# One sequence's end in front of the weighing, the recurrence's sigmoid on ScalarE, its root on GpSimd, and outer products in pairs

## The chip, the cores and the metric

The kernel runs on the eight cores of one Trainium2 chip. The batch has 16 sequences of 256 positions with 128 channels, float32; each core takes two sequences and works alone, with its own copy of the weights. The metric is the device time of one execution, in microseconds, on the slowest core.

## What is computed

Each sequence goes through six residual layers: a small feed-forward, a gated recurrence with attention on top of it (the "mixer"), the feed-forward again, a mixture of experts with attention (the "experts"), a second gated recurrence (the "recurrence"), and the experts again.

```python
x = x + 0.5 * ffn(layernorm(x))
x = x + mixer(layernorm(x))
x = x + 0.5 * ffn(layernorm(x))
x = x + 0.5 * experts(layernorm(x))
x = x + recurrence(layernorm(x))
x = x + 0.5 * experts(layernorm(x))

def recurrence(x):            # 16 heads of 8 channels
    q, k, v = x @ Wq, x @ Wk, x @ Wv
    gk = log_sigmoid(x @ Wg1 @ Wg2 + bg2) / 16
    for t in range(256):
        S = exp(gk[t])[..., None] * S + k[t][..., None] * v[t][..., None, :]
        o[t] = einsum('hdv,hd->hv', S, q[t]) * 8 ** -0.5
    o = o * rsqrt(mean(o * o, axis=-1) + 1e-5) * g_norm_w
    g = x @ Wg
    return (o * g * sigmoid(g)) @ Wo

def experts(x):               # 8 heads, 8 experts a head
    # one expert a head and position by the gates; its value weights make the
    # values, causal attention weighs them, its output weights make the result
    ...
```

## The kernel before

A sequence lies in SBUF as two tiles of 128 positions by 128 channels. Every engine (TensorE, ScalarE, VectorE, GpSimd and the DMA queue) runs one instruction stream in order, and all waiting is by semaphores. The order within each stream is written out by hand: a stage is a generator that yields the point at which its next step is due, and a loop calls `until(point)` on it as it passes its own points. So a list such as `GLA_AT["vector"]` says between which instructions of the main loop each step of the recurrence stands, engine by engine.

The main loop is four runs of the experts: run 0 (first sequence), run 1 (second sequence), run 2 (first sequence, second experts layer), run 3 (second sequence, the same). A run has the points 1 to 8 (heads: scores, their maxima and exponentials), 9 to 16 (the probabilities of each head are turned, line 1143; the values of every expert are made, lines 1117 to 1119, and VectorE selects them, line 1281), 17 (the weighing, line 1156: values by probabilities), and 18 to 33 (16 "expert outputs", line 1170). Each output needs a "pick" on VectorE (line 1326: mask times weighed sums; three buffers), and before outputs 0 and 2 VectorE scales half of the weighed sums (line 1318) with coefficients that a DMA has spread.

Other work is woven in. Beside run 0 goes the end of the second sequence's mixer with the feed-forward behind it: `END_AT` (transposes line 869, reciprocal and product lines 901 and 904, transposes line 879, output product line 886, residual add line 910) and `FFN_AT` (statistics, normalisation, product line 354, residual add line 389). Beside run 1 goes the recurrence of the first sequence, beside run 2 that of the second (`GLA_AT`). In each of runs 0 to 2 the front of the next run follows in the same stretch of outputs (`FRONT_AT`): statistics (line 164), GpSimd's power for the reciprocal root of the variance (line 174), normalisation (line 183), the turn on TensorE (line 198), the gates and the projections. Beside run 3 there is nothing.

The recurrence: two outer products (line 465, 128x256 each, from PSUM) and two scans (line 476) for each of four chunks on VectorE; GpSimd multiplies the states by the queries in two halves (line 485, 128x1024); TensorE sums them over a head's channels (line 495); ScalarE copies the sums, TensorE turns them into rows (line 1407); ScalarE squares the rows (line 1454) and VectorE reduces them (line 1505). The reciprocal root is guessed on ScalarE (lines 207 and 208: logarithm and exponential) and refined by one Newton step on VectorE (lines 213 to 215); the normalising product follows (line 1510). The gate: ScalarE copies it and makes exp(-g) (lines 1447 and 1448), GpSimd adds one (line 1473) and multiplies the gate by the norm weights (line 1475), VectorE takes the reciprocal (line 1502), GpSimd multiplies the two (line 1480) and the normalised rows by them (line 1484). TensorE turns the product (line 1412) and makes the output (line 1417), which VectorE adds to the residual (line 1514).

`all_`, `mixer_`, `moe_` and `gla_` in the names of tiles are the stage that owns the buffer; buffers are shared, so that the weighed sums are called `mixer_probs`, the gate `mixer_qk`, and the picks `all_turned_place` and `moe_picked`.

Of the kernel before, what the change touches and what calls it, by code (L numbers as in the profile page):

```python
# [19 lines left out]
ALU = mybir.AluOpType  # L20
# [6 lines left out]
P = 128  # L27
# [35 lines left out]
GLA_AT = {"tensor": (3, 5, 6, 7, 8, 9, 11, 12, 14, 17, 18, 22, 23), "scalar": (3, 3, 5, 6, 6, 7, 12, 20, 20, 27, 30),  # L63
          "pool": (2, 8, 13, 13, 14, 14, 14), "vector": (0, 1, 6, 8, 10, 12, 13, 16, 20, 22, 24)}
# [12 lines left out]
END_AT = {"tensor": (115, 116, 117), "scalar": (116,), "vector": (115, 118)}  # L77
FFN_AT = {"tensor": (120, 121), "scalar": (120,), "pool": (118, 119), "vector": (118, 119, 124)}
FRONT_AT = {"tensor": (25, 26, 26, 27), "scalar": (31, 32, 32, 32), "pool": (20, 20), "vector": (25, 25, 30, 32, 33)}
# [377 lines left out]
def outer_and_scan(dve, s, v_bank, v_bias, n, chunk):  # L457

    if chunk == 0:
        dve.wait_ge(s.qkT_ready, n + 1)  # L460
    dve.wait_ge(s.v_ready, of(n, chunk + 1, D // 2))
    for e in (2 * chunk, 2 * chunk + 1):
        v = v_bank[:, (e % 2) * T:(e % 2 + 1) * T]
        if v_bias is None:
            ins = dve.tensor_tensor(s.kv[:, e, :], v, s.kT[:, n, :], ALU.mult)
        else:
            ins = dve.scalar_tensor_tensor(s.kv[:, e, :], v, v_bias[:, e:e + 1], s.kT[:, n, :], ALU.add, ALU.mult)
        ins.then_inc(s.kv_done, 1)
# [870 lines left out]
def gla_stage(nc, k):  # L1339
# [12 lines left out]
    s.guess = s.sb("guess", [P, TILES * H])  # L1352
    s.rs = s.sb("rs", [P, TILES * H])
    s.minus_bg = s.sb("minus_bg", [P, 1])
    (s.low_psum, s.low_ready, s.gate_psum, s.gate_exp_ready, s.gate_ready, s.one_added, s.sigmoid_ready, s.o_sq_ready,
     s.z_ready, s.guess_ready, s.on_ready, s.gated_ready, s.on_turned, s.onT_ready, s.out_ready, s.x_done, s.oT_ready,
     s.o_rows, s.bg_ready) = s.sems(
        "low_psum", "low_ready", "gate_psum", "gate_exp_ready", "gate_ready", "one_added", "sigmoid_ready", "o_sq_ready",
        "z_ready", "guess_ready", "on_ready", "gated_ready", "on_turned", "onT_ready", "out_ready", "x_done", "oT_ready",
# [61 lines left out]
def gla_scalar(act, chain, k, s, n, at):  # L1421
# [25 lines left out]
    act.activation(s.gate[:], x[:, 0:TILES * C], ACT.Copy)  # L1447
    act.activation(s.gate_exp[:], x[:, 0:TILES * C], ACT.Exp, scale=-1.0).then_inc(s.gate_exp_ready, 1)
# [7 lines left out]
    root_guess(act, chain, s, s.ms, n)  # L1456
    yield at[10]
# [4 lines left out]
def gla_pool(pool, k, s, n, at):  # L1462
# [10 lines left out]
    pool.tensor_scalar(s.gate_exp[:], s.gate_exp[:], 1.0, None, ALU.add).then_inc(s.one_added, 1)  # L1473

# [6 lines left out]
    yield at[6]  # L1481
    pool.wait_ge(s.on_ready, n + 1)
# [4 lines left out]
def gla_vector(dve, chain, k, s, n, at):  # L1487
# [20 lines left out]
    yield at[9]  # L1508
    refine_root(dve, chain, s, s.ms, n)
    dve.tensor_tensor(s.on[:].rearrange("p t (e h) -> p t e h", h=H), u[:, 0:TILES * C].rearrange("p (t e h) -> p t e h", e=D, h=H),  # L1510
                      s.rs[:].rearrange("p (t h) -> p t h", h=H).unsqueeze(2).broadcast_to([P, TILES, D, H]), ALU.mult).then_inc(s.on_ready, 1)
    yield at[10]
# [7 lines left out]
def build(nc, dram, shapes, out):  # L1520
    k = Stage(nc, None, "all")
    with ExitStack() as stack, nc.Block() as block:
# [29 lines left out]
        k.minus_half = k.sb("minus_half", [P, TILES])  # L1552
# [212 lines left out]
```

## Time and profile before

| | us |
|---|---|
| median of 3 runs | 297.28 (296.82 to 298.05) |
| the profiled execution | 296.38 |
| its span on the slowest core (core 1) | 294.6 |
| its span on the fastest core (core 0) | 290.0 |

| engine, slowest core | busy us | share of the span |
|---|---|---|
| TensorE (PE) | 262.6 | 89% |
| VectorE (DVE) | 213.0 | 72% |
| ScalarE (ACT) | 124.7 | 42% |
| GpSimd (POOL) | 56.9 | 19% |

Busy shares are means over stages with different limits. A matmul's end is modelled, and consecutive ones overlap, so TensorE's busy time is not its time at its peak. PEld is TensorE's loading of weights, which overlaps its matmuls. A row of the timeline gives the start, the duration (of all its merged instructions), the engine, the line, the operation, the tiles written and read, the count, and in brackets the idle time before it with what ended it.

### The profile page before, as it was taken

The numbers are of one execution on the slowest core, as the hardware profiler recorded it, in microseconds if no ns is written. First come the engines' busy times: TensorE is split into PE (matmuls) and PEld (weight loads), VectorE is DVE, ScalarE is ACT, GpSimd is POOL, SyncE is SP. The second block draws the span as 40 slices with busy tenths as digits, with TensorE's granted clock in tenths as the row PEclk, the third lists the DMA queues.
The fourth block names the chain that finished last, engine by engine and source line by source line (L and its number), as shares of the span: only waits on it lengthen the run. The fifth ranks groups of instructions, "written<-read, shape, count | busy, mean of one in ns | idle before, by whom it ended". The sixth has DMA issues, their size and how long they took to land.

```text
span 294.6 us, 5158 instructions; the slowest of 8 cores (290.0 to 294.6 us)
## 1 busy us (share of the span) xinstructions
PE 262.6 (89%) x1933; PEld 198.7 (67%) x1933; DVE 213.0 (72%) x532; ACT 124.7 (42%) x356; POOL 56.9 (19%) x57
## 2 busy tenths in 40 slices
PE   8878799998799998789999788799987969999896
PEld 6556576447655566789767457796764759867696
DVE  2648978938396547575869987579698966797683
ACT  2154365832578971013378411215971104377000
POOL 5222005991100000120000441200035121000000
PEclk9999999999999999699999999999998999999999
DMA  7994000000009320000191200005702000066200
GB/s 170 321 334 174 0 2 0 3 0 2 0 4 200 88 75 0 2 0 2 22 238 33 72 2 2 0 0 129 164 5 72 0 0 2 23 163 140 57 2 18
DMA packets 7433, 18.57 MB, mean 63 GB/s; under 512 B 944, under 2 KB 4464, under 8 KB 7152
## 3 DMA queue, kind: packets, MB, share of 16 engines
q1 hardware_dynamic: 7408, 18.24, 23.7%
q8 instruction: 15, 0.25, 0.4%
q14 instruction: 10, 0.08, 0.1%
HBM read 17.81 MB, written 0.43 MB: 62 GB/s over the span
## 4 chain that ended last, share of the span: by engine, by line
PE 51%; DVE 27%; issue 7%; POOL 6%; ACT 5%; DMA 3%; POOLq 0%; SPq 0%; DVEq 0%; ACTq 0%
PE bank L1170 14%; DVE all_states L476 5%; PE bank L191 4%; PE bank L1117 4%; PE bank L809 3%; DVE mixer_vaug L1281 3%; PE bank L1119 3%; PE bank L1118 3%; DVE all_turned_place L1326 2%; PE bank L793 2%; DVE all_norm L183 2%; POOL all_rstd L174 2%; PE bank L1102 2%; PE bank L1100 2%; POOL all_prod L485 2%
## 5 line engine op out<-in xcount | busy, mean ns | idle before, releaser
L1281 DVE COPY_PREDICATED mixer_vaug<-moe_onehot,bank 128x512 f32<-128x512 uint32 x64 | 45.1, 728 | 15.9 <-PE bank L1119 15.7
L1170 PE MATMUL bank<-all_pack_moe_o,all_turned_place 128*128 128x128 f32 x352 | 46.8, 283 | 4.3 <-DVE all_turned_place L1326 4.0
L1170 PEld LDWEIGHTS bank<-all_pack_moe_o,all_turned_place 128*128 128x128 f32 x352 | 43.4, 197 | 6.3 <-issue 3.5
L191 PE MATMUL bank<-all_clock_rows 128*128 128x256 bf16 x275 | 38.5, 288 | 1.1 <-POOL all_clock_rows L239 1.1
L1326 DVE TENSOR_TENSOR all_turned_place<-moe_masks,mixer_probs 128x512 f32<-128x512 bf16 x44 | 30.7, 716 | 12.1 <-PE bank L1170 11.9
L1117 PE MATMUL bank<-all_experts_high,moe_n_high 128*128 128x512 f32 x64 | 30.7, 480 | 4.2 <-DVE mixer_vaug L1281 4.1
L191 PEld LDWEIGHTS bank<-all_clock_rows 128*128 128x128 bf16 x275 | 26.8, 103 | 9.6 <-issue 2.9
L1214 ACT ACTIVATE mixer_probs<-mixer_probs,moe_minus_max 128x128 f32<-128x128 f32 x64 | 28.3, 444 | 5.9 <-DVE moe_minus_max L1293 5.8
L476 DVE TENSOR_TENSOR_SCAN all_states<-all_decay,all_states 128x256 f32<-128x256 f32 x32 | 27.5, 899 | 0.0
L1223 ACT ACTIVATE all_turned_place<-bank,moe_top_gate 128x256 f32<-128x256 f32 x64 | 23.2, 418 | 10.0 <-PE bank L1143 9.8
L174 POOL TENSOR_TENSOR all_rstd<-all_var_eps,all_minus_half 128x2 f32<-128x2 f32 x12 | 8.8, 731 | 90.9 <-DVE all_var_eps L169 90.7
L1119 PE MATMUL bank<-all_experts_high,moe_n_low 128*128 128x512 f32 x64 | 25.5, 398 | 0.0
L1118 PE MATMUL bank<-all_low_moe_v,moe_n_high 128*128 128x512 f32 x64 | 25.2, 394 | 0.0
L1170 PE MATMUL bank<-all_pack_moe_o,moe_picked 128*128 128x128 f32 x160 | 22.5, 286 | 1.7 <-DVE moe_picked L1326 1.4
L1170 PEld LDWEIGHTS bank<-all_pack_moe_o,moe_picked 128*128 128x128 f32 x160 | 20.3, 199 | 2.6 <-DVE moe_picked L1326 2.6
L1117 PEld LDWEIGHTS bank<-all_experts_high,moe_n_high 128*128 128x128 f32 x64 | 12.0, 188 | 13.2 <-DVE mixer_vaug L1281 9.9
L485 POOL TENSOR_TENSOR all_prod<-all_states,all_qT 128x1024 f32<-128x1024 f32 x6 | 14.2, 2373 | 30.3 <-DVE all_states L476 30.3
L1293 DVE CUSTOM_DVE_ANT_0 mixer_probs<-bank,all_pack_moe_masks 128x128 f32<-128x128 f32 x64 | 19.0, 355 | 1.0 <-PE bank L1102 0.6
L1326 DVE TENSOR_TENSOR moe_picked<-moe_masks,mixer_probs 128x512 f32<-128x512 bf16 x20 | 15.0, 751 | 2.3 <-PE bank L1170 1.6
L1143 PE MATMUL bank<-all_pack_ffn,mixer_probs 128*128 128x128 f32 x96 | 16.2, 278 | 0.2
L1143 PEld LDWEIGHTS bank<-all_pack_ffn,mixer_probs 128*128 128x128 f32 x96 | 11.4, 140 | 5.7 <-ACT all_turned_place L1223 2.7
L1119 PEld LDWEIGHTS bank<-all_experts_high,moe_n_low 128*128 128x128 f32 x64 | 12.1, 189 | 2.8
(212 smaller groups left out, 440.4 us busy)
## 6 DMA issues: line engine op xcount, KB each, us to landing
moe_masks<-masks_out SPq DMA_DIRECT2D x32, 256.0 KB, 6.2
all_pack_moe_v<-in_moe_v SPq DMA_DIRECT2D x1, 2048.0 KB, 16.7
all_pack_moe_o<-in_moe_o SPq DMA_DIRECT2D x1, 2048.0 KB, 22.4
moe_coefs<-coefs_out SPq DMA_DIRECT2D x8, 256.0 KB, 4.1
all_pack_mix_back<-in_mix_back SPq DMA_DIRECT2D x1, 640.0 KB, 8.9
all_pack_moe_front<-in_moe_front SPq DMA_DIRECT2D x1, 608.0 KB, 11.2
all_pack_mix_front<-in_mix_front SPq DMA_DIRECT2D x1, 581.5 KB, 7.0
all_pack_gla<-in_gla SPq DMA_DIRECT2D x1, 520.5 KB, 22.9
```

The source lines that it names most:

```text
L191: pe.matmul(k.bank[bank][:, T:2 * T], k.clock_rows[:, 0:P], k.clock_rows[:], start=fresh, stop=True, skip_group_check=True)
L476: dve.tensor_tensor_scan(s.M[:, e, :], s.decay[:, n, :], s.kv[:, e, :], 0.0, ALU.mult, ALU.add).then_inc(s.scan_done, 1)
L485: eng.tensor_tensor(s.prod[:, e, :], s.M[:, e, :], s.qT[:, n, :].unsqueeze(1).broadcast_to([P, D // 2, T]), ALU.mult).then_inc(s.prod_read ...
L1117: pe.matmul(out, high, k.experts_high[:, e, :], start=True, stop=False)
L1118: pe.matmul(out, high, k.experts_low[:, e, :], start=False, stop=False)
L1119: pe.matmul(out, low, k.experts_high[:, e, :], start=False, stop=True).then_inc(s.experts_ready, 1)
L1143: ins = pe.transpose(s_banks[h % 2][:, b * P:(b + 1) * P], s.probs[:, h, b * P:(b + 1) * P], w["ident"])
L1170: ins = pe.matmul(acc[:, t * C:(t + 1) * C], s.picked[g % 3][:, j, t * P:(t + 1) * P], w["moe_o"][:, p, e + j, :], start=(g == 0 and j == ...
L1214: ins = act.activation(s.probs[:, h, at], s.probs[:, h, at], ACT.Exp, scale=-1.0, bias=s.minus_max[:, h, t:t + 1], accum_out=s.sums[:, t * ...
L1223: ins = act.activation(s.probsT[:, h, at], s_banks[h % 2][:, at], ACT.Copy, scale=s.top_gate[:, t * EH + h:t * EH + h + 1])
L1281: dve.copy_predicated(s.values[:, t, :, :], s.onehot[:, t, :, e:e + 1].bitcast(U32).broadcast_to([P, EH, EK]), e_banks[j % 2][:, :].rearra ...
L1326: dve.tensor_tensor(s.picked[g % 3], s.masks[:, p, e:e + 2, :], s.oT[:, p, :].unsqueeze(1).broadcast_to([P, 2, T]), ALU.mult).then_inc(s.p ...
```

## The change

Four edits are made together. The end of the second sequence's mixer in run 0 is moved ahead by one point on every engine, so that its output product and residual add stand in front of the weighing, and the feed-forward's steps move with it. In the recurrence the sigmoid is made as exp(-log(1 + exp(-g))) by ScalarE, in place of GpSimd's addition and VectorE's reciprocal. The reciprocal root is one power on GpSimd (128x32), in place of ScalarE's guess and VectorE's Newton step. The two outer products of a chunk become one instruction of 128x512 where there is no bias (the recurrence; the mixer keeps two). The points of the recurrence's other steps, and those of the next run's front, are written anew.

```diff
-GLA_AT = {"tensor": (3, 5, 6, 7, 8, 9, 11, 12, 14, 17, 18, 22, 23), "scalar": (3, 3, 5, 6, 6, 7, 12, 20, 20, 27, 30),
-          "pool": (2, 8, 13, 13, 14, 14, 14), "vector": (0, 1, 6, 8, 10, 12, 13, 16, 20, 22, 24)}
+GLA_AT = {"tensor": (3, 5, 6, 7, 8, 9, 11, 12, 14, 16, 17, 22, 23), "scalar": (3, 3, 5, 6, 6, 7, 17, 17, 20, 27),
+          "pool": (2, 8, 13, 13, 17, 17, 20, 21), "vector": (0, 1, 6, 8, 10, 12, 13, 20, 21, 25)}
-END_AT = {"tensor": (115, 116, 117), "scalar": (116,), "vector": (115, 118)}
-FFN_AT = {"tensor": (120, 121), "scalar": (120,), "pool": (118, 119), "vector": (118, 119, 124)}
-FRONT_AT = {"tensor": (25, 26, 26, 27), "scalar": (31, 32, 32, 32), "pool": (20, 20), "vector": (25, 25, 30, 32, 33)}
+END_AT = {"tensor": (114, 115, 116), "scalar": (115,), "vector": (114, 116)}
+FFN_AT = {"tensor": (119, 120), "scalar": (119,), "pool": (116, 118), "vector": (116, 118, 123)}
+FRONT_AT = {"tensor": (26, 27, 27, 28), "scalar": (31, 32, 32, 32), "pool": (25, 25), "vector": (25, 26, 31, 32, 33)}
...
 def outer_and_scan(dve, s, v_bank, v_bias, n, chunk):
...
+    if v_bias is None:
+        dve.tensor_tensor(s.kv[:, 2 * chunk:2 * chunk + 2, :], v_bank[:, :].rearrange("p (e t) -> p e t", t=T),
+                          s.kT[:, n, :].unsqueeze(1).broadcast_to([P, 2, T]), ALU.mult).then_inc(s.kv_done, 2)
+    else:
+        for e in (2 * chunk, 2 * chunk + 1):
+            dve.scalar_tensor_tensor(s.kv[:, e, :], v_bank[:, (e % 2) * T:(e % 2 + 1) * T], v_bias[:, e:e + 1],
+                                     s.kT[:, n, :], ALU.add, ALU.mult).then_inc(s.kv_done, 1)
...
 def gla_scalar(act, chain, k, s, n, at):
...
     yield at[6]
     act.wait_ge(s.gate_psum, n + 1)
-    act.activation(s.gate[:], x[:, 0:TILES * C], ACT.Copy)
-    act.activation(s.gate_exp[:], x[:, 0:TILES * C], ACT.Exp, scale=-1.0).then_inc(s.gate_exp_ready, 1)
+    chain.link(act.activation(s.gate_exp[:], x[:, 0:TILES * C], ACT.Exp, scale=-1.0))
+    act.activation(s.gate[:], x[:, 0:TILES * C], ACT.Copy).then_inc(s.gate_exp_ready, 1)
+    chain.link(act.activation(s.gate_exp[:], s.gate_exp[:], ACT.Ln, bias=1.0))
+    act.activation(s.gate_exp[:], s.gate_exp[:], ACT.Exp, scale=-1.0).then_inc(s.sigmoid_ready, 1)
...
     yield at[9]
-    root_guess(act, chain, s, s.ms, n)
-    yield at[10]
...
 def gla_pool(pool, k, s, n, at):
...
     pool.wait_ge(s.gate_exp_ready, n + 1)
-    pool.tensor_scalar(s.gate_exp[:], s.gate_exp[:], 1.0, None, ALU.add).then_inc(s.one_added, 1)
...
     yield at[6]
+    pool.wait_ge(s.z_ready, n + 1)
+    pool.tensor_tensor(s.rs[:], s.ms[:], k.minus_half[:], ALU.pow).then_inc(s.root_ready, 1)
+    yield at[7]
...
 def gla_vector(dve, chain, k, s, n, at):
...
     yield at[7]
-    dve.wait_ge(s.one_added, n + 1)
-    dve.reciprocal(s.gate_exp[:], s.gate_exp[:]).then_inc(s.sigmoid_ready, 1)
-    yield at[8]
     dve.wait_ge(s.o_sq_ready, n + 1)
...
-    yield at[9]
-    refine_root(dve, chain, s, s.ms, n)
+    yield at[8]
+    dve.wait_ge(s.root_ready, n + 1)
...
-        k.minus_half = k.sb("minus_half", [P, TILES])
+        k.minus_half = k.sb("minus_half", [P, TILES * H])
```

## Rows read from the trace of the kernel before

**Rows 1.** The page's first line: spans of the cores.

```profile
span 294.6 us, 5158 instructions; the slowest of 8 cores (290.0 to 294.6 us)
```

**Rows 2.** Timeline, TensorE of core 1, run 0's tail.

```profile
112.35 2.88 PE L1156 MATMUL bank<-all_turned_place,mixer_vaug 128*64 128x256 f32 x32
115.16 0.71 PE L886 MATMUL bank<-all_pack_mix_back,mixer_onT 128*128 128x128 f32 x4
115.70 1.06 PE L1170 MATMUL bank<-all_pack_moe_o,all_turned_place 128*128 128x128 f32 x8
...
120.52 2.07 PE L1170 MATMUL bank<-all_pack_moe_o,moe_picked 128*128 128x128 f32 x8 [1.38 <-DVE moe_picked L1326]
...
130.16 0.42 PE L198 MATMUL bank<-all_pack_ffn,all_norm 128*128 128x128 f32 x2 [0.50 <-DVE all_norm L183]
```

**Rows 3.** Stretch of core 1: length; PE, PEld, DVE, ACT, POOL busy; granted clock; DMA.

```profile
122.00:123.00 1.00, 1.00 (x6) 1.00 (x6) 0.37 (x1) 0.00 (x0) 0.00 (x0) 0.50 0.00 0
```

**Rows 4.** Busy times by stretch, core 0, same columns.

```profile
117.00:126.00 9.00, 7.45 (x62) 7.07 (x62) 6.71 (x18) 0.38 (x1) 2.00 (x3) 1.00 0.01 2
```

**Rows 5.** Timeline, TensorE of core 0, run 0's tail.

```profile
114.81 1.06 PE L1170 MATMUL bank<-all_pack_moe_o,all_turned_place 128*128 128x128 f32 x8
...
126.41 0.41 PE L198 MATMUL bank<-all_pack_ffn,all_norm 128*128 128x128 f32 x2 [0.50 <-DVE all_norm L183]
```

**Rows 6.** Chain that ended last, run 1: start, time, what.

```profile
158.66 1.24 DVE mixer_vaug L1281 x2
160.24 0.67 DVE all_states L465 x2
...
168.20 2.37 POOL all_prod L485
170.57 0.83 POOL mixer_qk L1473
```

**Rows 7.** Timeline, VectorE of core 1, run 1's tail.

```profile
171.43 1.75 DVE L1502 RECIPROCAL mixer_qk<-mixer_qk 128x256 f32<-128x256 f32 x1 [0.90 <-POOL mixer_qk L1473]
...
176.49 0.59 DVE L1505 TENSOR_REDUCE gla_ms<-mixer_qk_sq 128x32 f32<-128x256 f32 x1
...
182.56 0.42 DVE L1514 TENSOR_TENSOR all_x<-all_x,bank 128x256 f32<-128x256 f32 x1 [1.32 <-PE bank L1417]
...
183.50 0.48 DVE L164 BATCH_NORM_STATS2 all_stats<-all_x 128x6 f32<-128x128 f32 x2
```

**Rows 8.** Timeline, TensorE of core 1, run 1's tail.

```profile
169.69 0.65 PE L1156 MATMUL bank<-all_turned_place,mixer_vaug 128*64 128x256 f32 x4
...
170.58 2.39 PE L1156 MATMUL bank<-all_turned_place,mixer_vaug 128*64 128x128 f32 x28 [0.24 <-DVE mixer_vaug L1281]
...
172.90 0.64 PE L495 MATMUL bank<-all_prod,all_pack_mix_back 128*32 128x256 f32 x8
...
174.69 1.13 PE L1170 MATMUL bank<-all_pack_moe_o,all_turned_place 128*128 128x128 f32 x8 [1.15 <-DVE all_turned_place L1326]
...
186.05 0.41 PE L198 MATMUL bank<-all_pack_ffn,all_norm 128*128 128x128 f32 x2 [1.26 <-DVE all_norm L183]
```

**Rows 9.** Timeline, VectorE of core 1, run 0's tail.

```profile
114.04 0.69 DVE L1318 TENSOR_TENSOR mixer_probs<-bank,moe_coefs 128x512 f32<-128x512 f32 x1 [1.26 <-PE bank L1156]
114.77 0.69 DVE L1326 TENSOR_TENSOR all_turned_place<-moe_masks,mixer_probs 128x512 f32<-128x512 bf16 x1
```

**Rows 10.** Chain that ended last, run 3.

```profile
277.24 14.62 PE bank L1170 x128
```

**Rows 11.** Timeline, ScalarE of core 1, run 1's tail.

```profile
173.61 0.38 ACT L1451 ACTIVATE mixer_qk_sq<-bank 128x256 f32<-128x256 f32 x1 [5.18 <-PE bank L495]
```

**Rows 12.** Group of GpSimd's powers, and one in the timeline.

```profile
L174 POOL TENSOR_TENSOR all_rstd<-all_var_eps,all_minus_half 128x2 f32<-128x2 f32 x12 | 8.8, 731 | 90.9 <-DVE all_var_eps L169 90.7
...
117.41 1.06 POOL L174 TENSOR_TENSOR all_rstd<-all_var_eps,all_minus_half 128x2 f32<-128x2 f32 x1 [40.31 <-DVE all_var_eps L169]
```

**Rows 13.** Timeline, TensorE of core 1, run 2's weighing.

```profile
226.32 4.09 PE L1156 MATMUL bank<-all_turned_place,mixer_vaug 128*64 128x256 f32 x32
```

More of the change, by code:

```diff
@@ L461, in outer_and_scan @@
     dve.wait_ge(s.v_ready, of(n, chunk + 1, D // 2))
[L462 to L468, printed above, removed]
+    if v_bias is None:
[5 more added lines that the diff above has]
+                                     s.kT[:, n, :], ALU.add, ALU.mult).then_inc(s.kv_done, 1)
     if chunk == 0:
@@ L1351, in gla_stage @@
     s.ms = s.sb("ms", [P, TILES * H])
-    s.guess = s.sb("guess", [P, TILES * H])
     s.rs = s.sb("rs", [P, TILES * H])
     s.minus_bg = s.sb("minus_bg", [P, 1])
-    (s.low_psum, s.low_ready, s.gate_psum, s.gate_exp_ready, s.gate_ready, s.one_added, s.sigmoid_ready, s.o_sq_ready,
-     s.z_ready, s.guess_ready, s.on_ready, s.gated_ready, s.on_turned, s.onT_ready, s.out_ready, s.x_done, s.oT_ready,
+    (s.low_psum, s.low_ready, s.gate_psum, s.gate_exp_ready, s.gate_ready, s.sigmoid_ready, s.o_sq_ready,
+     s.z_ready, s.root_ready, s.on_ready, s.gated_ready, s.on_turned, s.onT_ready, s.out_ready, s.x_done, s.oT_ready,
      s.o_rows, s.bg_ready) = s.sems(
-        "low_psum", "low_ready", "gate_psum", "gate_exp_ready", "gate_ready", "one_added", "sigmoid_ready", "o_sq_ready",
-        "z_ready", "guess_ready", "on_ready", "gated_ready", "on_turned", "onT_ready", "out_ready", "x_done", "oT_ready",
+        "low_psum", "low_ready", "gate_psum", "gate_exp_ready", "gate_ready", "sigmoid_ready", "o_sq_ready",
+        "z_ready", "root_ready", "on_ready", "gated_ready", "on_turned", "onT_ready", "out_ready", "x_done", "oT_ready",
         "o_rows", "bg_ready")
@@ L1507, in gla_vector @@
     dve.tensor_scalar(s.ms[:], s.ms[:], 1.0 / D, RMS_EPS, ALU.mult, ALU.add).then_inc(s.z_ready, 1)
-    yield at[9]
-    refine_root(dve, chain, s, s.ms, n)
+    yield at[8]
+    dve.wait_ge(s.root_ready, n + 1)
     dve.tensor_tensor(s.on[:].rearrange("p t (e h) -> p t e h", h=H), u[:, 0:TILES * C].rearrange("p (t e h) -> p t e h", e=D, h=H),
                       s.rs[:].rearrange("p (t h) -> p t h", h=H).unsqueeze(2).broadcast_to([P, TILES, D, H]), ALU.mult).then_inc(s.on_ready, 1)
-    yield at[10]
+    yield at[9]
     dve.wait_ge(s.out_ready, n + 1)
```

## The prediction, made before the change was run

> **What bounds the kernel now.** I read the page first, then the spans of the cores, the chain that ended last, and the timelines of the two tails in question. The slowest core has 294.6 us, the fastest 290.0 [rows 1]; the profiled execution took 296.38 us, so 1.78 us lie around the span, and the median shown (297.28) is 0.9 us above it. No single engine sets the end: in the tails of the expert runs TensorE waits for a pick of VectorE, which waits for something else in its own queue.
>
> In run 0's tail TensorE starts expert output 0 at 115.70 and idles before each of the next two, 1.38 us before output 2 [rows 2]. VectorE makes these picks late, because the residual add, the statistics and the normalisation of the second sequence stand between them. After the gaps the granted clock is 0.50, the lower of its two levels (1.2 against 2.4 GHz) [rows 3], and output 2 takes 2.07 us [rows 2]. Core 0 has the same program and keeps the full clock there [rows 4]: from output 0 to the turn of the next run's normalised tile (line 198) it needs 126.41 - 114.81 = 11.60 us [rows 5], core 1 130.16 - 115.70 = 14.46 [rows 2]. So the fall of the clock costs core 1 2.86 us, and the gaps come on top of it on every core.
>
> In run 1's tail (run 2 repeats it) the chain goes through GpSimd's second product and its adding of one [rows 6] to VectorE's reciprocal, 1.75 us from 171.43 [rows 7]. Only behind that does VectorE scale the weighed sums (line 1318), and output 0 starts at 174.69, though the weighing was issued from 169.69 and 170.58 on [rows 8]. Later the turn on line 198 waits 1.26 us for the normalisation [rows 8].
>
> **Run 0's second sequence.** Its transposes, copies and products move ahead by one head, the same instructions as before. The output product (line 886, 115.70 - 115.16 = 0.54 us) now stands in front of the weighing, which needs 115.16 - 112.35 = 2.81 us [rows 2] and starts 0.55 later. Of that 0.4 reaches output 0, whose pick used to be made while line 886 ran (from 114.77 [rows 9]). In return the residual add, the statistics and GpSimd's power are done while TensorE weighs, and only the normalisation of two tiles is left between the picks. One output takes 14.62 / 16 = 0.91 us where nothing holds it [rows 10]. From output 0 to the turn of line 198 there are nine outputs now instead of eight (the front's steps are put one later): 9 x 0.91 = 8.2, about 0.7 for the feed-forward's turn and product (the turn alone shows 0.41 [rows 5]), and an estimated 0.3 of waiting for picks, together 9.2 us. Against core 0's 11.60, plus 0.91 for the extra output, less the 0.4, this gains **2.9 us**. On core 1 the gaps that preceded the fall of the clock are gone, and with them its 2.86: **5.8 us**.
>
> **Outer products in pairs.** Four pairs a run. Two narrow products take 0.67 us until the first scan [rows 6]; the second hides the wait for the first. The nearest wide form is line 1318 (128x512 from PSUM), whose dependent successor starts 114.77 - 114.04 = 0.73 us later [rows 9]. The bounds are a loss of 0.06 us a pair and a gain of 0.05 (copies of that size follow each other at 1.24 / 2 = 0.62 [rows 6]). I take a loss of 0.05, 0.2 a run, since the scans wait for the product; VectorE goes without a pause there, so it counts in full. The Trainium skill, "VectorE: DVE Perf Modes", section on the TRN2 errata, says that each instruction pays a fixed latency, so that wide tiles are cheaper than many narrow ones; its 58 cycles, an estimated 0.06 us at 0.96 GHz, would turn the eight pairs from a loss of 0.4 into a gain of 0.5 us, and the sum below into 288.
>
> **Sigmoid on ScalarE.** VectorE loses 1.75 us a run [rows 7], GpSimd the 0.83 of adding one [rows 6]. ScalarE makes four activations of about 0.4 instead of two, some 1.7 us with its waits for itself. They stand behind the last turned probabilities, where it idles for 5.18 us [rows 11]. Queued behind them is the copy of the state sums, which can't start before 171.2 (below); without that cover a microsecond would fall on it. GpSimd's two gate products, from 170.57 on, are needed only by the gated product, which VectorE's normalising product releases microseconds later. I put these at nothing.
>
> What the reciprocal leaves is taken up at once. The second half of the state sums now stands in front of the weighing in TensorE's queue; it waits for GpSimd's product until 170.57 [rows 6], where the weighing used to resume at 170.58 [rows 8]. The sums (172.90 on before, 0.64 us with the overlap of the next [rows 8]) run first, the weighing from 171.2 to 174.0; its first half is ready 114.04 - 112.35 = 1.69 us after its start [rows 2, 9], at 172.9, or 173.1 with the pairs. Before, the scaling could start when the reciprocal ended, at 171.43 + 1.75 = 173.2. **So the 1.75 us are worth some 0.1 us here.** What stood behind the weighing (the sums, the transposes of the state rows) now lies ahead of output 0.
>
> **The root on GpSimd.** ScalarE's two and VectorE's three small operations go; a power of 128x32 comes, and VectorE's normalising product waits for it, with picks 4 and later queued behind. The trace has only the power of 128x2: 731 ns in the mean, 1.06 us once beside picks [rows 12]. Below, 30 more columns cost 30 x 2.37 / 1024 us = 0.07 as in a plain product of 128x1024 [rows 6], so 0.80; above, all of it goes by columns, 16 x 0.731 = 11.7 us. I take p = 1.1, from the row of the same operation beside picks. The Trainium skill, "GPSIMD Engine Reference", section "Key points", says that GpSimd contends with VectorE for SBUF where that reads two SBUF inputs, as a pick does; the 1.06 beside 0.73 agrees. At 0.73 the two runs would gain 0.7 us more.
>
> The reduction starts when it did, at 176.49 [rows 7], with the same picks ahead of it; 0.8 us later its sums are ready, 177.3. Power to 178.4, then product and pick 4, 1.1 us: output 4 at 179.5. It ends at 180.4, when the gated product is ready too; its transposes, output 5 and the out product bring the residual add at about 182.2 (before 182.56 [rows 7]). The statistics began 0.94 us after the add [rows 7], as a pick stood between, and begin about 0.4 after it now. The turn on line 198 came 186.05 - 182.56 = 3.49 us after the add [rows 7, 8] and comes 2.9 after it: 185.1, with one output more done. Gain: 186.05 + 0.91 - 185.1 = 1.8, in general 2.9 - p, a run: **3.6 us** for two. The positions that change no order (GpSimd's front step, ScalarE's copies) cost nothing: those queues have nothing in between.
>
> **Sum.** Core 1: 294.6 - 5.8 - 3.6 = 285.2; core 0: 290.0 - 2.9 - 3.6 = 283.5. In front of the weighing TensorE now idles from 169.69 to 170.6 (it used to begin [rows 8]), and in run 2 the clock of core 1 had fallen at that place already: the weighing took 4.09 us for 2.88 [rows 2, 13]. I add 1.2 for one such fall on the slowest core. 286.4 + 1.78 = 288.2 by the profiled execution, and with 0.9 more for the median **289 us**.
>
> **The rivals.**
> *The power goes by columns* (slower). At 11.7 us a run loses 8.8: 296.4 - 5.8 + 17.6 = 308 us, and TensorE's long idling could bring falls of the clock, 2.86 each. It decides from p = 5.8 (5.8 + 2 x (2.9 - p) = 0), with two falls from 2.9. For it: 0.73 us for two columns is far above a plain product's price a column. Against it: nothing shows how much of the 0.73 is a start.
> *The power lies between*, 2 to 5 us: by the same formula 290 to 296 us.
> *The clock falls in runs 1 and 2 on the slowest core* and costs the full 2.86 each: 289 - 1.2 + 5.7 = 293.5 us. For it the row of 4.09 us; against it that run 1 kept the clock on the same core.
> *Run 0's move is hidden*, because picks wait there for the coefficients' transfer instead: then only the 3.6 us are left, 293.7 us. Against it: the wait ahead of the scaling at 114.04 ended with TensorE [rows 9].
>
> **How the numbers follow.** Forecast 0.58 (285 to 291 by itself); power by columns 0.16; between 0.14; falls of the clock 0.08; hidden 0.04. The range of 284.5 to 297 leaves out the first rival and a little of the forecast's lower side, under 2 in 10. A measurement of this kernel tells about 0.5%, 1.5 us, from no change. Forecast, falls, hidden and half of the middle are faster (0.78), 0.05 within, 0.17 slower.
>
> **What would show it.** Right: line 886 ahead of line 1156 in run 0, gaps between outputs under 0.5 us and the full clock there; in run 1 the sums' second half ahead of the weighing, behind about 1 us of idling; line 1318 hardly earlier than before; a power of 128x32 near 1 us. Wrong: a power of several microseconds, VectorE's normalising product waiting for it and TensorE idle after output 3; a granted clock of 0.50 in the tails of runs 1 and 2 on most cores.

## The result, and the profile after

The change makes the kernel slower: 303.47 us median (302.93 to 305.67), against 297.05 (296.33 to 298.05) for the kernel before on the same chip, a ratio of 1.0228 [1.0169, 1.0287]. The profiled execution took 302.93 us. The forecast was 289.0, in a range of 284.5 to 297. Executions in which cores of one die ran several per cent longer at a lower clock are left out, here and below, which leaves a single one of the version called "after, with filling" and two of "Newton, with filling".

The page of the changed kernel begins with its span (before: [rows 1]):

```profile
span 301.1 us, 5148 instructions; the slowest of 8 cores (298.5 to 301.1 us)
```

Every core now needs longer than the slowest one did. Core 4 is the slowest; its busy times by stretch (the columns of [rows 3]; the last but two is the granted clock):

```profile
110.00:135.00 25.00, 24.29 (x210) 22.23 (x209) 19.36 (x43) 4.84 (x12) 3.94 (x4) 1.00 0.01 1
164.00:170.00 6.00, 5.88 (x47) 3.82 (x48) 2.10 (x5) 0.77 (x2) 1.38 (x3) 0.72 0.00 0
170.00:178.00 8.00, 3.60 (x30) 3.21 (x28) 2.60 (x6) 0.00 (x0) 5.82 (x1) 1.00 0.00 0
178.00:186.00 8.00, 7.04 (x38) 7.04 (x38) 5.17 (x12) 0.38 (x1) 1.54 (x2) 0.57 0.01 2
...
226.00:232.00 6.00, 5.76 (x31) 3.19 (x33) 1.46 (x3) 1.21 (x4) 3.01 (x3) 0.50 0.00 0
...
240.00:248.00 8.00, 5.24 (x32) 5.24 (x33) 4.23 (x8) 0.38 (x1) 2.75 (x2) 0.61 0.00 0
```

Run 0's tail, the first row, is as hoped: TensorE busy throughout at the full clock, where core 1 had fallen to 0.50 [rows 3]. Run 1's tail is not. From 170 to 178 TensorE works for 3.60 of 8 us while GpSimd does one instruction, and the clock is low just ahead of that and just behind it; run 2 shows the same (226 to 232, 240 to 248). The timeline of core 4 tells what happens (line 1503 ends the mean of squares, 1480 is the power, 1506 the normalising product, 1331 the run's last addition):

```profile
106.28 0.64 PE L809 MATMUL bank<-all_states,mixer_second_vaug 128*32 128x256 f32 x8
...
111.26 0.61 PE L886 MATMUL bank<-all_pack_mix_back,mixer_onT 128*128 128x128 f32 x4
111.79 2.84 PE L1156 MATMUL bank<-all_turned_place,mixer_vaug 128*64 128x256 f32 x32
115.01 2.18 PE L1170 MATMUL bank<-all_pack_moe_o,all_turned_place 128*128 128x128 f32 x16 [0.38 <-DVE all_turned_place L1326]
...
124.31 0.41 PE L198 MATMUL bank<-all_pack_ffn,all_norm 128*128 128x128 f32 x2
...
135.00 0.49 PE L1100 MATMUL bank<-moe_kT,moe_qT 64*128 64x128 f32 x4
...
162.29 0.50 PE L1117 MATMUL bank<-all_experts_high,moe_n_high 128*128 128x512 f32 x1 [1.21 <-DVE mixer_vaug L1281]
...
163.28 0.73 DVE L1281 COPY_PREDICATED mixer_vaug<-moe_onehot,bank 128x512 f32<-128x512 uint32 x1 [0.43 <-PE bank L1119]
...
164.12 0.89 PE L495 MATMUL bank<-all_prod,all_pack_mix_back 128*32 128x256 f32 x8 [0.87 <-POOL all_prod L485]
...
164.94 4.20 PE L1156 MATMUL bank<-all_turned_place,mixer_vaug 128*64 128x256 f32 x32
...
167.88 0.69 DVE L1318 TENSOR_TENSOR mixer_probs<-bank,moe_coefs 128x512 f32<-128x512 f32 x1 [3.87 <-PE bank L1156]
...
171.77 0.18 DVE L1503 TENSOR_SCALAR gla_ms<-gla_ms 128x32 f32<-128x32 f32 x1
...
172.03 5.82 POOL L1480 TENSOR_TENSOR gla_rs<-gla_ms,all_minus_half 128x32 f32<-128x32 f32 x1 [6.50 <-DVE gla_ms L1503]
...
177.88 0.42 DVE L1506 TENSOR_TENSOR mixer_on<-bank,gla_rs 128x256 f32<-128x256 f32 x1 [5.33 <-POOL gla_rs L1480]
...
178.96 2.08 PE L1170 MATMUL bank<-all_pack_moe_o,all_turned_place 128*128 128x128 f32 x8 [5.20 <-DVE all_turned_place L1326]
...
187.42 0.42 PE L198 MATMUL bank<-all_pack_ffn,all_norm 128*128 128x128 f32 x2
...
198.21 0.43 DVE L1331 SCALAR_TENSOR_TENSOR all_x<-bank,all_x 128x256 f32<-128x256 f32 x1 [0.73 <-PE bank L1170]
...
227.54 0.73 DVE L1281 COPY_PREDICATED mixer_vaug<-moe_onehot,bank 128x512 f32<-128x512 uint32 x1 [1.12 <-PE bank L1119]
...
228.75 4.71 PE L1156 MATMUL bank<-all_turned_place,mixer_vaug 128*64 128x256 f32 x32
...
242.76 2.08 PE L1170 MATMUL bank<-all_pack_moe_o,all_turned_place 128*128 128x128 f32 x8 [5.20 <-DVE all_turned_place L1326]
...
261.34 0.42 DVE L1331 SCALAR_TENSOR_TENSOR all_x<-bank,all_x 128x256 f32<-128x256 f32 x1 [0.73 <-PE bank L1170]
```

The power of 128x32 takes 5.82 us, not 1.1. The normalising product waits 5.33 us for it, output 4's pick is queued behind that product, TensorE idles 5.20 us, and then output 4 takes 2.08 us instead of about 1.1. In front of the weighing TensorE waits 1.21 us for a select and 0.87 for GpSimd's product, and the weighing takes 4.20 us (2.88 and 2.84 in run 0, [rows 2] and above). The fall behind the power is on every core: none needs less than 32.4 us for the stretch that is defined next. The fall in front of the weighing is in run 1 on cores 1 and 4 alone, in run 2 on six cores.

For the accounts below I use one stretch, from the start of the last select (line 1281) to the run's last addition (line 1331). Before, run 1 of core 1 needed 197.75 - 169.79 = 27.96 us, and core 0 27.95. The forecast took 1.8 off, so 26.16.

```profile
169.79 0.73 DVE L1281 COPY_PREDICATED mixer_vaug<-moe_onehot,bank 128x512 f32<-128x512 uint32 x1 [0.42 <-PE bank L1119]
...
197.75 0.42 DVE L1331 SCALAR_TENSOR_TENSOR all_x<-bank,all_x 128x256 f32<-128x256 f32 x1 [0.79 <-PE bank L1170]
```

After, core 4 needs 198.21 - 163.28 = 34.93 us in run 1 and 261.34 - 227.54 = 33.80 in run 2: 8.8 and 7.6 more than forecast, 16.4 together. Less the 1.2 that was allowed for one fall of the clock, that is 15.2, against 301.1 - 286.4 = 14.7 us by which the span missed. So the whole miss lies in these two stretches. The power explains 2 x (5.82 - 1.1) = 9.4 of it; the rest, some 7, should be the clock. The experiments test that division.

### The profile page after: what moved, and what is told of

Read it like the earlier page. It is cut to its first block, busy times and chain, and to the rows that moved or that the text cites. A ratio compares the mean times of both kernels' runs of the same rounds, so it can differ in the third digit from the quotient of the medians.

```text
span 301.1 us, 5148 instructions; the slowest of 8 cores (298.5 to 301.1 us)
## 1 busy us (share of the span) xinstructions
PE 267.1 (89%) x1933; PEld 202.8 (67%) x1933; DVE 208.2 (69%) x516; ACT 125.3 (42%) x356; POOL 68.1 (23%) x57
## 4 chain that ended last, share of the span: by engine, by line
PE 54%; DVE 21%; issue 11%; POOL 8%; ACT 5%; POOLq 0%; DVEq 0%; ACTq 0%
PE bank L1170 17%; DVE all_states L476 4%; PE bank L1117 4%; POOL gla_rs L1480 4%; PE bank L191 4%; PE bank L809 3%; PE bank L1119 3%; PE bank L1118 3%; DVE mixer_vaug L1281 3%; PE bank L793 2%; PE bank L1143 2%; PE bank L1102 2%; PE bank L1100 2%; DVE all_states L463 2%; POOL all_prod L485 2%
## 5 line engine op out<-in xcount | busy, mean ns | idle before, releaser
L1170 PE MATMUL bank<-all_pack_moe_o,all_turned_place 128*128 128x128 f32 x352 | 47.5, 287 | 11.6 <-DVE all_turned_place L1326 11.3
L191 PE MATMUL bank<-all_clock_rows 128*128 128x256 bf16 x275 | 37.7, 284 | 1.1 <-POOL all_clock_rows L239 1.1
L174 POOL TENSOR_TENSOR all_rstd<-all_var_eps,all_minus_half 128x2 f32<-128x2 f32 x12 | 9.5, 793 | 87.6 <-DVE all_var_eps L169 87.5
L1170 PEld LDWEIGHTS bank<-all_pack_moe_o,moe_picked 128*128 128x128 f32 x160 | 21.0, 204 | 0.8 <-DVE moe_picked L1326 0.7
L1156 PE MATMUL bank<-all_turned_place,mixer_vaug 128*64 128x256 f32 (+1 forms) x128 | 14.8, 394 | 0.2 <-ACT all_turned_place L1223 0.2
```

Source lines behind the costliest of these rows:

```text
L191: pe.matmul(k.bank[bank][:, T:2 * T], k.clock_rows[:, 0:P], k.clock_rows[:], start=fresh, stop=True, skip_group_check=True)
L1170: ins = pe.matmul(acc[:, t * C:(t + 1) * C], s.picked[g % 3][:, j, t * P:(t + 1) * P], w["moe_o"][:, p, e + j, :], start=(g == 0 and j == ...
```

## The experiments

All versions whose time is compared stand in one table (the run on the power's widths, which only adds work, is left out); the interval is that of the ratio to the kernel before on the same chip. "Newton" is the root as before: the guess and one Newton step.

| kernel | us, median | ratio |
|---|---|---|
| power of two columns only | 290.2 | 0.9773 [0.9742, 0.9803] |
| Newton root in the changed kernel | 291.2 | 0.9827 [0.9768, 0.9886] |
| power alone, in the kernel before | 306.0 | 1.0299 [1.0262, 1.0336] |
| run 0's move alone | 292.9 | 0.9866 [0.9824, 0.9907] |
| sigmoid alone | 294.9 | 0.9933 [0.9890, 0.9977] |
| after, with filling | 299.7 | one execution |
| Newton, with filling | 289.6 | 0.9768 [0.9711, 0.9826] |
| Newton, weighing first | 289.9 | 0.9779 [0.9742, 0.9816] |
| after, power needed late | 293.3 | 0.9866 [0.9842, 0.9889] |
| Newton, weighing first, filled early | 288.3 | 0.9703 [0.9682, 0.9725] |
| the same, narrow outer products | 287.2 | 0.9671 [0.9646, 0.9695] |

**The price of the power by width.** Powers of six widths, each twice, at the very end of GpSimd's stream of the kernel before.

```diff
+            for size in (2, 4, 8, 16, 32, 64, 2, 4, 8, 16, 32, 64):
+                pool.tensor_tensor(k.trial_out[:, at:at + size], k.trial_in[:, 0:size], k.trial_half[:, 0:size], ALU.pow)
+                at += size
```

> The kernel before with powers of 2, 4, 8, 16, 32 and 64 columns, each twice, behind GpSimd's last work (its results are used by nothing). Theory from the two widths seen, 0.73 us at 2 columns and 5.82 at 32: 0.17 us a column and 0.39 to start, so 1.07, 1.75, 3.1, 5.8 and 11.3 us. The rival that the price goes by blocks of columns: steps, with 4 or 8 columns at the price of 2.

The groups of GpSimd by shape (count, then busy time and mean ns of one):

```profile
L1657 POOL TENSOR_TENSOR all_trial_out<-all_trial_in,all_trial_half 128x64 f32<-128x64 f32 x2 | 21.1, 10544 | 0.0
...
L1657 POOL TENSOR_TENSOR all_trial_out<-all_trial_in,all_trial_half 128x32 f32<-128x32 f32 x2 | 11.2, 5608 | 0.0
...
L1657 POOL TENSOR_TENSOR all_trial_out<-all_trial_in,all_trial_half 128x2 f32<-128x2 f32 x2 | 1.4, 692 | 0.0
```

The slope is (10.544 - 0.692) / 62 = 0.16 us a column, so 0.69 - 0.32 = 0.37 of the power of two columns is a start. Neither bound of the prediction was near: the price goes by columns, but at less than half of 0.731 / 2.

**The changed kernel, with the power of two columns.** The other 30 of the 32 roots are left out; they stay at one.

```diff
+    pool.memset(k.gla.rs[:], 1.0).then_inc(k.filled, 1)
...
-    pool.tensor_tensor(s.rs[:], s.ms[:], k.minus_half[:], ALU.pow).then_inc(s.root_ready, 1)
+    if n == 0:
+        pool.wait_ge(k.filled, 4)
+    pool.tensor_tensor(s.rs[:, 0:2], s.ms[:, 0:2], k.minus_half[:, 0:2], ALU.pow).then_inc(s.root_ready, 1)
```

> The changed kernel, but GpSimd's power is taken of 2 of its 32 columns only (the other 30 roots stay at 1, so this leaves out most of the root). Theory A: the loss is the power's price, 5.82 us where 1.1 was assumed, and what TensorE's waiting for it brings; the other edits gain what the prediction gave them. With the power at 0.8 to 1.1 us the time is then 288 to 291 us, the figure of the prediction. Theory B: the recurrence's new order loses by itself, because the state sums stand in front of the weighing and the clock falls there: the time stays above 295 us.

The timeline of its core 6, which kept the full clock (lines of the kernel stand up to three later here):

```profile
164.29 0.73 DVE L1282 COPY_PREDICATED mixer_vaug<-moe_onehot,bank 128x512 f32<-128x512 uint32 x1 [0.43 <-PE bank L1120]
...
171.47 1.08 POOL L1483 TENSOR_TENSOR gla_rs<-gla_ms,all_minus_half 128x2 f32<-128x2 f32 x1 [4.93 <-DVE gla_ms L1506]
...
190.59 0.42 DVE L1332 SCALAR_TENSOR_TENSOR all_x<-bank,all_x 128x256 f32<-128x256 f32 x1 [0.73 <-PE bank L1171]
```

This gives the power the assumed price, 1.08 us, and the stretch is 190.59 - 164.29 = 26.30 against the forecast's 26.16; the kernel needs 290.2 us. With that one number put right, the prediction's sum holds. How much of it is the root's is another matter, which the Newton version shows below.

**The root as before, in the changed kernel; the power alone, in the kernel before.**

The first edit is shown; the second is the opposite one, in the kernel before.

```diff
...
+    root_guess(act, chain, s, s.ms, n)
...
-    pool.tensor_tensor(s.rs[:], s.ms[:], k.minus_half[:], ALU.pow).then_inc(s.root_ready, 1)
...
-    dve.wait_ge(s.root_ready, n + 1)
+    refine_root(dve, chain, s, s.ms, n)
```

> The changed kernel with the root as before: guess on ScalarE, one Newton step on VectorE, at the points of the new order. Theory A: the guess and its refinement stand for a price of about 1.3 us (two activations of 0.26, three small operations of 0.22, a wait each), so 2.9 - 1.3 = 1.6 us gained in each of runs 1 and 2, and run 0's gain stays: 288 to 291 us. Theory B (the new order loses by itself): 295 us or more.

> The kernel before with the root alone moved to GpSimd. Theory A: in the kernel before the root takes 1.9 us from the sums of squares to the normalising product; the power takes 5.8, so each of runs 1 and 2 grows by 4 us, and TensorE's idling of some 5 us makes the clock fall, up to 2.9 us each: 305 to 311 us, more than the whole change. Theory B (most of the loss is in the new order): 297 to 301 us, since picks 0 to 4 are made ahead of the wait here.

The Newton version's 291.2 us lie just above the 288 to 291 that were expected. The power alone costs 9 us; taken out of the changed kernel it gives 303.5 - 291.2 = 12.3. These are medians of the slowest core, which do not part the power from the clock. With the power alone run 1's stretch is 33.5 us on every core, 5.6 more than before. The timeline of the Newton version, on core 4, which kept the full clock:

```profile
164.27 0.73 DVE L1281 COPY_PREDICATED mixer_vaug<-moe_onehot,bank 128x512 f32<-128x512 uint32 x1 [0.43 <-PE bank L1119]
...
167.31 0.69 DVE L1318 TENSOR_TENSOR mixer_probs<-bank,moe_coefs 128x512 f32<-128x512 f32 x1 [2.31 <-PE bank L1156]
...
190.62 0.42 DVE L1331 SCALAR_TENSOR_TENSOR all_x<-bank,all_x 128x256 f32<-128x256 f32 x1 [0.73 <-PE bank L1170]
```

The stretch is 26.35 us: even at the assumed price the power would have saved nothing to speak of against guess and Newton step (26.30). So what the stretch gains against 27.96 comes from the order of the other steps and the sigmoid, not from where the root is made. From the select to line 1318 it needs 3.04 us, the changed kernel's core 4 167.88 - 163.28 = 4.60. The same instructions wait for the same things, and only the clock differs, so the fall in front of the weighing costs 1.56 us (the changed kernel's own cores that kept the clock there need 3.02 to 3.05). The other cores of the Newton version show that these falls don't need the power; on its core 7, the slowest, at 292.3 us, busy times by stretch:

```profile
166.00:171.00 5.00, 4.99 (x42) 2.79 (x36) 1.53 (x3) 0.39 (x1) 1.08 (x2) 0.72 0.00 0
222.00:227.00 5.00, 5.00 (x34) 3.05 (x36) 1.54 (x3) 0.38 (x1) 1.21 (x2) 0.51 0.00 0
```

**Run 0's move alone, and the sigmoid alone**: each is put into the kernel before by itself, the sigmoid with TensorE's order left as it was.

```diff
-END_AT = {"tensor": (115, 116, 117), "scalar": (116,), "vector": (115, 118)}
-FFN_AT = {"tensor": (120, 121), "scalar": (120,), "pool": (118, 119), "vector": (118, 119, 124)}
+END_AT = {"tensor": (114, 115, 116), "scalar": (115,), "vector": (114, 116)}
+FFN_AT = {"tensor": (119, 120), "scalar": (119,), "pool": (116, 118), "vector": (116, 118, 123)}
```

```diff
...
+    chain.link(act.activation(s.gate_exp[:], s.gate_exp[:], ACT.Ln, bias=1.0))
+    act.activation(s.gate_exp[:], s.gate_exp[:], ACT.Exp, scale=-1.0).then_inc(s.sigmoid_ready, 1)
...
-    pool.tensor_scalar(s.gate_exp[:], s.gate_exp[:], 1.0, None, ALU.add).then_inc(s.one_added, 1)
...
-    dve.reciprocal(s.gate_exp[:], s.gate_exp[:]).then_inc(s.sigmoid_ready, 1)
```

> The kernel before with only the end of the second sequence moved in run 0 (END_AT and FFN_AT; the front's points as before). Theory A: the gaps between outputs 0 to 2 go, 2.9 us less 0.5 for the front's wait that stays, and with them the fall of the clock (2.86 us) on the cores that had it: 291.5 to 293.5 us. The other view, that the gain of run 0 is hidden by a later wait: 296 to 298 us.

> The kernel before with the sigmoid alone moved to ScalarE, TensorE's order unchanged. Theory of the prediction: the reciprocal's 1.75 us are worth little in the change only because the state sums stand in front of the weighing there. With the old order the scaling of line 1318 starts when the weighing's first half is ready, some 1.2 us earlier than before, in each of runs 1 and 2: 294 to 295.5 us. The other view, that the reciprocal was off the path: 296.5 to 297.5 us.

Both are faster, by 4.1 and 2.2 us in the medians. So the rival that run 0's move is hidden falls. The sigmoid alone shortens the stretch of core 2 to 26.75 us, by 1.2: with the weighing first in TensorE's queue, the reciprocal's time does come back.

**Filling TensorE's idle time.** Products of zeros, as the kernel already makes at its start (line 191), eight of them in front of the sums' second half; in the changed kernel also 44 behind output 3.

```diff
+    pe.wait_ge(k.moe.coefsT_ready, n + 2)
+    keep_clock(pe, k, S_BANKS[2], 8, fresh=True)
     sum_states(pe, k, s, v[:, 0:T], n, 1)
...
+    keep_clock(pe, k, S_BANKS[2], 44)
```

> The changed kernel with products of zeros (as the kernel uses elsewhere to keep the clock) put into TensorE's two long waits of each recurrence: 8 in front of the second half of the state sums, 44 behind output 3. The power still takes 5.8 us. Theory: of the 14 us between this change and what was forecast, 2 x 4.7 are the power's wait itself and the rest are falls of the clock that the waits bring (the weighing 4.20 us for 2.84, the outputs behind the power at half speed). With the clock kept, 295 to 298 us. If the wait itself is all of it, the time stays at 302 to 304.

> The changed kernel with the root as before, and 8 products of zeros in front of the second half of the state sums, where TensorE idles 0.87 and 1.22 us. Theory: what still parts that kernel (291.2 us, its slowest core 292.3 with four stretches of low clock, its undisturbed ones 285) from the forecast are falls of the clock at that place: 286.5 to 288.5 us. If the filling itself costs or doesn't keep the clock: 291 us or more.

Both miss their expectation, at 299.7 and 289.6 us. The timeline of the filled changed kernel, core 7, behind the power:

```profile
179.56 1.16 PE L1170 MATMUL bank<-all_pack_moe_o,all_turned_place 128*128 128x128 f32 x8 [0.39 <-DVE all_turned_place L1326]
...
185.69 0.41 PE L198 MATMUL bank<-all_pack_ffn,all_norm 128*128 128x128 f32 x2
```

There the filling works: output 4 takes 1.16 us, and from it to the turn pass 6.13 us, against 187.42 - 178.96 = 8.46 in the changed kernel. So the fall behind the power costs 2.33 us on core 4, and its excess of 8.8 in run 1 is 4.72 of power, 1.56 and 2.33 of clock. Core 0 of the same filled run kept the full clock throughout the stretch, so there the power's price stands alone:

```profile
163.92 0.73 DVE L1281 COPY_PREDICATED mixer_vaug<-moe_onehot,bank 128x512 f32<-128x512 uint32 x1 [0.44 <-PE bank L1119]
...
194.94 0.42 DVE L1331 SCALAR_TENSOR_TENSOR all_x<-bank,all_x 128x256 f32<-128x256 f32 x1 [0.72 <-PE bank L1170]
```

It needs 31.02 us, 4.72 more than the 26.30 with the power of two columns, where the powers differ by 5.82 - 1.08 = 4.74.

In front of the weighing the filling comes too late, as core 7 of the Newton version with filling shows in run 2:

```profile
217.71 0.50 PE L1117 MATMUL bank<-all_experts_high,moe_n_high 128*128 128x512 f32 x1 [1.20 <-DVE mixer_vaug L1281]
...
218.34 0.63 PE L1119 MATMUL bank<-all_experts_high,moe_n_low 128*128 128x512 f32 x1
218.77 1.93 PE L191 MATMUL bank<-all_clock_rows 128*128 128x256 bf16 x8
```

The clock has fallen by line 1119, behind the wait of 1.20 us for the select (0.63 us, 0.39 to 0.40 at the full clock), and the eight products, at that clock, take 1.93 us and hold up the sums, which start only at 220.63.

**The weighing first again, and the filling ahead of that wait.** The first edit gives the Newton version TensorE's order before, weighing ahead of the sums; the second adds to it the eight products of zeros, one head earlier than above.

```diff
-GLA_AT = {"tensor": (3, 5, 6, 7, 8, 9, 11, 12, 14, 16, 17, 22, 23), "scalar": (3, 3, 5, 6, 6, 7, 17, 17, 20, 20, 27),
+GLA_AT = {"tensor": (3, 5, 6, 7, 8, 9, 11, 12, 14, 17, 18, 22, 23), "scalar": (3, 3, 5, 6, 6, 7, 17, 17, 20, 20, 27),
```

```diff
-GLA_AT = {"tensor": (3, 5, 6, 7, 8, 9, 11, 12, 14, 17, 18, 22, 23), "scalar": (3, 3, 5, 6, 6, 7, 17, 17, 20, 20, 27),
+GLA_AT = {"tensor": (3, 5, 6, 7, 8, 9, 11, 12, 14, 15, 17, 18, 22, 23), "scalar": (3, 3, 5, 6, 6, 7, 17, 17, 20, 20, 27),
...
+    keep_clock(pe, k, S_BANKS[2], 8, fresh=True)
```

> The changed kernel with the root as before, and TensorE's order in the recurrence as before: second half of the state sums behind the weighing, transposes of the state rows behind output 0. Theory: the weighing no longer waits for GpSimd's product, output 0 comes about 1 us earlier and there is no idling of 0.87 us in front of it, so fewer falls of the clock; the normalisation comes as late as before or later: 288 to 290.5 us. If the place of the sums doesn't matter: 291 us.

> The changed kernel with the root as before, TensorE's order in the recurrence as before, and 8 products of zeros in front of the last turned head, where TensorE waits for VectorE's scans. Theory: of the 289.9 us with that order some 2 us are a fall of the clock in run 1 in front of the weighing on three cores; with it kept 287 to 289 us. If the filling holds TensorE up: 290 us or more.

Core 2 of the first, at the full clock in run 1, on the timeline:

```profile
163.47 0.73 DVE L1281 COPY_PREDICATED mixer_vaug<-moe_onehot,bank 128x512 f32<-128x512 uint32 x1 [0.44 <-PE bank L1119]
...
189.07 0.42 DVE L1331 SCALAR_TENSOR_TENSOR all_x<-bank,all_x 128x256 f32<-128x256 f32 x1 [0.73 <-PE bank L1170]
```

The stretch is 25.60 us, 0.75 less than with the sums first. On cores 0, 1, 3 and 4, where the clock fell, run 1's is 26.0 to 26.3. With the filling ahead it is 25.58 to 25.61 in runs 1 and 2 on all eight cores, at a granted clock of 1.00: the filling keeps the clock. On the cores that had lost it this is worth 0.4 to 0.7 us in the stretch and 0.5 to 0.7 just ahead of it, 1.1 to 1.2 together, where some 2 were expected.

The second needs 288.3 us, its cores 282.7 to 286.4, and what parts these lies for the most part in run 3. There the scaling of line 1318 waits for the coefficients' transfer, on core 1, the slowest:

```profile
265.95 0.69 DVE L1318 TENSOR_TENSOR mixer_probs<-bank,moe_coefs 128x512 f32<-128x512 f32 x1 [3.12 <-DMA moe_coefs<-coefs_out]
```

Run 3's stretch is 21.60 us there, against 18.20 on core 0, where the scaling waits 1.26 us for TensorE. Without the filling all eight cores wait for that transfer, 1.9 to 4.1 us, and need 18.8 to 23.6; on core 7 of the Newton version it is 3.36 of the 7.3 us by which it is behind core 4. So the medians of the faster versions in the table are in part set by this wait, and the stretches of runs 1 and 2 compare the edits more cleanly.

**Narrow outer products** in that kernel, two of 128x256 in place of one of 128x512.

```diff
-        dve.tensor_tensor(s.kv[:, 2 * chunk:2 * chunk + 2, :], v_bank[:, :].rearrange("p (e t) -> p e t", t=T),
...
+    for e in (2 * chunk, 2 * chunk + 1):
+        v = v_bank[:, (e % 2) * T:(e % 2 + 1) * T]
+            ins = dve.tensor_tensor(s.kv[:, e, :], v, s.kT[:, n, :], ALU.mult)
```

> The kernel of newton_first_filled with the outer products as before, two narrow ones a chunk. Theory: a pair costs 0.05 us more than two narrow products, 0.4 us over eight, so this one is 0.2 to 0.6 us faster, too little to be told from no change by the times; in the profile two narrow products take 0.65 to 0.67 us until the first scan, the pair 0.71 to 0.77. By the rule that wide tiles save a fixed cost it would be 0.5 us slower.

The medians differ by 1.15 us with overlapping intervals, so the ratio doesn't settle it; the rows do. From one run's last addition to the next run's last select, where the outer products lie, every core needs 28.17 to 28.20 us (run 1) and 28.25 to 28.29 (run 2) with pairs, and 27.92 to 27.94 and 27.97 to 28.00 without: 0.5 us for the eight pairs, 0.06 each. The rest of the 1.15 lies outside runs 1 and 2, where run 3's stretch varies with the wait just shown. VectorE's timeline of core 4, paired and then narrow:

```profile
150.52 0.68 DVE L463 TENSOR_TENSOR all_states<-bank,all_kT 128x512 f32<-128x512 f32 x1
151.30 1.27 DVE L476 TENSOR_TENSOR_SCAN all_states<-all_decay,all_states 128x256 f32<-128x256 f32 x2
```

```profile
150.67 0.74 DVE L465 TENSOR_TENSOR all_states<-bank,all_kT 128x256 f32<-128x256 f32 x2
151.33 1.26 DVE L476 TENSOR_TENSOR_SCAN all_states<-all_decay,all_states 128x256 f32<-128x256 f32 x2
```

The wide product is shorter, 0.68 for 0.74 us, but the scan starts 0.78 behind it and 0.66 behind the first narrow one. The Trainium skill, "VectorE: DVE Perf Modes", section on the TRN2 errata, says that one large tile pays its latency once and many small ones pay it each. The trace agrees for the products by themselves (0.68 against 0.74 us). The start of the scan, which is on the path, goes the other way, and there the measurement decides. The 58 cycles that the prediction took from that section of the Trainium skill are its figure for SBUF to SBUF; for a source in PSUM, as one of the product's two is, it has 120. This is the version with the lowest median, 3.3% under the kernel before.

**The full power, needed later.** In the changed kernel the normalising product moves behind pick 9, and what follows it with it, the next run's front included.

```diff
...
-          "pool": (2, 8, 13, 13, 17, 17, 20, 21), "vector": (0, 1, 6, 8, 10, 12, 13, 20, 21, 25)}
+          "pool": (2, 8, 13, 13, 17, 17, 20, 28), "vector": (0, 1, 6, 8, 10, 12, 13, 20, 27, 30)}
+LATE_AT = {"tensor": (32, 33, 33, 33), "scalar": (31, 32, 32, 32), "pool": (30, 30), "vector": (30, 31, 33, 33, 33)}
```

> The changed kernel with its normalising product put behind pick 9 instead of pick 3, the later steps of the recurrence and the next run's front (runs 1 and 2) behind it in turn; the power still takes 5.8 us. Theory A: what costs is that picks 4 and later are queued behind the wait for the power; with six picks in between the wait is gone, outputs run on, no clock falls there, and what is left is a front that comes some 2 us a run too late for the outputs that are left to cover it: 293 to 297 us. Theory B: the power costs by running at all (it takes VectorE's time beside the picks): 300 us or more.

The power still takes 5.82 us, but the kernel needs 293.3 us. Core 1, which kept the full clock in run 1, shows why (lines stand one later here):

```profile
163.64 0.73 DVE L1282 COPY_PREDICATED mixer_vaug<-moe_onehot,bank 128x512 f32<-128x512 uint32 x1 [0.42 <-PE bank L1120]
...
176.68 0.42 DVE L1507 TENSOR_TENSOR mixer_on<-bank,gla_rs 128x256 f32<-128x256 f32 x1 [0.71 <-POOL gla_rs L1481]
...
190.28 0.42 DVE L1332 SCALAR_TENSOR_TENSOR all_x<-bank,all_x 128x256 f32<-128x256 f32 x1
```

VectorE waits 0.71 us for the power instead of 5.33, and the stretch is 26.64 us, 0.34 above the one with two columns. So it isn't GpSimd's 5.82 us by themselves that cost time, but that VectorE, and behind it TensorE, stood still for them. Against 290.2 us 3 are left; in run 2 the clock fell in front of the weighing on every core (0.76 to 0.88 from 219 to 226).

## Why the prediction was wrong, step by step

**The root on GpSimd**: this step failed. "I take p = 1.1, from the row of the same operation beside picks" was mis-sized; p is 5.82. Its formula, 2.9 - p a run, held at p = 1.08 (1.66 gained in the stretch with two columns, 1.8 forecast) and in its slope (4.72 more at p = 5.82 with the clock kept). But its 2.9 is not the root's: guess and Newton step in the new order gain 1.6 as well, so the term booked under the root what the new places of the other steps gave. At 5.82 it gives a loss of 2.9 a run, which cancels run 0's 5.8 on core 1: 297 us with the 1.2 for the clock left out. The row that was chosen measured something else than width: two columns alone take 0.69 us and beside picks 1.06 to 1.08, so its extra 0.37 goes with the neighbour. The nearest row could not tell start from slope, and the value between the bounds of 0.80 and 11.7 was put by the lower one with no row for it. The Trainium skill, "GPSIMD Engine Reference", section "Engine selection", puts adding, multiplying or taking the maximum of two inputs at about twice VectorE's time. Carried over to the power, an estimate by it from the 0.18 us of line 1503 (128x32) would be 0.4; the trace of this power says 5.82.

**The clock**: the second mis-sized term. One fall of 1.2 us was allowed; core 4 has four, of 1.56 and 2.33 in run 1 and what is left, 7.6 - 4.7 = 2.9, for both in run 2 (weighing 4.71 us, output 4 2.08), some 7 us in all. The row of 4.09 us from which the 1.2 was taken was no price on the path: core 1's stretch in that run was 27.66 us, core 0's 28.02. The rivals saw both parts, but apart: a power by columns, which "decides from p = 5.8 (5.8 + 2 x (2.9 - p) = 0), with two falls from 2.9", was the case that came, at half its price, 303.5 us where 308 was worked out; the falls by themselves had a chance of 0.08, while here they came behind TensorE's waits. (The shares that it adds up as faster come to 0.77, not 0.78.)

**Run 0's second sequence** was right. Line 886 stands ahead of the weighing, and from output 0 to the turn pass 124.31 - 115.01 = 9.30 us (forecast 9.2) at the full clock. From line 809 to the next run's first scores core 4 needs 135.00 - 106.28 = 28.72 us, where core 0 of the kernel before needed 31.61, which is 2.89 less (2.9). The rows of that core 0:

```profile
106.39 0.64 PE L809 MATMUL bank<-all_states,mixer_second_vaug 128*32 128x256 f32 x8
...
138.00 0.49 PE L1100 MATMUL bank<-moe_kT,moe_qT 64*128 64x128 f32 x4
```

**Outer products in pairs** lose 0.06 us a pair, 0.25 a run, where 0.05 and 0.2 were forecast.

**Sigmoid on ScalarE**: it was put at no cost, and no row shows one. That the reciprocal's 1.75 us are taken up by the sums in front of the weighing is borne out too: alone it is worth 1.2 a run, and with the weighing first the Newton version's stretch is 0.75 shorter.

What stays open is why, of cores with the same waits in front of the weighing, some keep the clock and some don't: core 3 of the changed kernel waits as core 4 does in run 1 and showed 1.00 there. Open too is why the transfer of run 3's coefficients comes late on some cores of the faster versions.

## What to carry to other kernels

A price read at one small size is no price at another: before an operation is widened, its start and its slope need two sizes, and a missing one calls for the condition under which the other end decides. A slow instruction on an idle engine costs what is queued behind its consumer, so either its consumer moves back or the instruction stays away. Where the clock follows TensorE's idling, each new wait in front of a dense stretch can have a second price behind it, and work that bridges it has to stand ahead of the wait. And before two fast versions are compared by the slowest core's time, see in which stretch that core lost it.

## What the runs showed of the hardware

GpSimd's power of 128 partitions costs about 0.37 us and 0.16 for each column: 0.69 us at 2 columns, 2.90 at 16, 5.61 at 32, 10.54 at 64, while a plain product of 128x1024 takes 2.37 [rows 6]. The slope and the start are estimates from these rows. Behind a wait of TensorE of about 1.2 us the granted clock was 0.50 from 226 to 232 on core 4 of the changed kernel, and 1.00 from 164 to 170 behind the same wait in run 1 on its core 3.
